# A fused five-block transformer forward on one core: the pre-attention norm of the last two token groups, moved from the end of the first feed-forward into the first steps of the attention

## Chip, core and metric

One core of one Trainium2 chip runs the whole program as a single launch. The metric is device time in microseconds; the kernel before takes 1751.86 us as the median of three runs (1751.22 to 1754.31).

Engine names: PE is TensorE, DVE is VectorE, ACT is ScalarE, POOL is GpSimd, SP is SyncE. Every engine works through its own list of instructions in order and waits on semaphores where a result of another engine is needed. PSUM is the accumulator memory of eight banks, SBUF the on-chip working memory of 128 partitions.

## What is computed

The input `x` has 8 batches of 512 tokens of 128 channels, 4096 rows in all. The reference, cut to its frame:

```python
x = x + 0.5 * L0_ffn(layernorm(x))          # gated feed-forward, hidden 384, dequantised int weights
x = x + L0_attn(layernorm(x))               # 16 heads of 64, relative bias, causal softmax, "@ Wp + bp"
x = x + 0.5 * L0_ffn(layernorm(x))
x = x + 0.5 * L1_moe(layernorm(x))          # 8 experts, top 2, capacity
x = x + L1_attn(layernorm(x))               # 16 heads of 8, slopes by distance
x = x + 0.5 * L1_moe(layernorm(x))
```

with `layernorm(x) = (x - mean) / sqrt(var + 1e-5)` over the 128 channels of a row. The change concerns the second of these layer norms, the one that stands ahead of the first attention.

## The kernel before

**Tiling.** The rows stay in SBUF as `x[128, 32, 128]`, 32 tiles of 128 rows. Four tiles are a group of 512 rows, and a group is one batch of the attention: 8 groups, 8 batches. All matmuls of the part in question are fp32 products made of three products of rounded halves (high and low parts), so each operand is stored as a high part (`...h`) and a low part (`...l`). `XTh` and `XTl` hold the normalised rows turned over (channels on the partitions), 512 columns for each group. The attention reads its input from there only.

**Layer norm** (`layer_norm`, lines 91 to 170) is a set of eight pieces that the engines' lists call one at a time:
- `stats` (DVE, L107): `bn_stats` for one tile; `start` (DVE, L114, L116): `bn_aggr` for each tile of a piece of rows, and variance plus epsilon in `ve`. A piece is 8 tiles, two groups, for the norm in question (`CUTS2`).
- `power` (POOL, L121): `rs = ve ** -0.5`; `newton` (DVE, L127 to L135): five small operations that refine it and give `rstd` and `shift`.
- `normalise` (ACT, L144): four activations, one for each tile of a group; `turn` (PE, L154): four transposes into a PSUM bank; `high` (ACT, L159) and `low` (DVE, L163): the high and low part into `XTh` and `XTl`.

**First feed-forward** (`first_ffn`). Loop over 8 groups `g`; in each, for three slices of the hidden size, the up and gate products, SiLU and product, then the down product of the group before and the residual add (`add`, DVE, L368). The norm ahead of the attention (`after`) runs some four groups behind in the same lists. For its groups 0 to 3 it lies between the matmuls of later groups; for groups 4 to 7 it comes at the end of the lists:

```python
after.turn(pe, GROUPS - 4)                       # PE
down(GROUPS - 1)
for g in range(GROUPS - 3, GROUPS):
    after.turn(pe, g)
```

POOL adds the attention's output bias `row` to the rows of a group once they have been normalised (`added`, L242). SP loads the weights, writes and reads back the skewed bias, and then fills two slot buffers and two tails in HBM with the tile `blank` (L211, L214; 18 transfers, counted by the semaphore `blanked`).

**Between two blocks** all engines meet at a barrier (for the first feed-forward line 200, for the attention line 788). Then each set of semaphores of the block is cleared by POOL, with a barrier of all engines behind it (`clear`, lines 71 and 72). The first feed-forward has four sets: two norms, its own, and that of the attention's constants. The attention has one.

**First attention** (`wide_attention`). 64 steps `n`, one for each pair of heads of each batch, 8 steps a batch; step `n` also finishes `m = n - 1`. The lists of one step, cut to what matters here:
- PE: query projection of `n + 1` into the bank `pm` (L807 to L809), scores of `n` (L818), transposes of the probabilities of `m` (L840), key projection of `n + 1` into `pm`, more scores and transposes, the values of unit `n + 3` into `pm` (L829 to L831), and the product of probabilities and values of `m` into `po` (L848). In steps 5, 9, 13, ... the output projection follows (L860).
- ACT: high part of the output of `m - 1` (L970), high part of the query of `n + 1` (L951), copies of transposes (L966), high part of the key, exponentials of `n` (L961), values (L956).
- DVE: reciprocal for head `a = 1` of `m` (L1032), low part of the output (L1042), low part of the query (L1015), copies of transposes (L1038), maxima with bias (L1025), the reciprocal for head `a = 0`.
- POOL: for each of the two heads `a`, four multiplications of the probabilities by the reciprocals, of widths 512, 384, 128 and 256 (L796). PE's transposes of `m` wait for them.

`pm` is used in turns within a step: query, key, values, and where there is one, the output projection. The output's halves lie in a ring of `RING = PART + 2 = 6` slots.

## Time and profile before

| what | value |
|---|---|
| median of three runs | 1751.86 us (1751.22 to 1754.31) |
| the profiled execution, its own time | 1751.62 us |
| its span, first to last instruction | 1749.6 us |
| mean granted TensorE clock | 0.925 |
| busy PE / DVE / ACT / POOL | 84% / 69% / 64% / 45% of the span |
| first feed-forward, to its last instruction | 0 to 98.2 us |
| exit and clears | 98.2 to 100.9 us |
| first attention, first matmul to last residual add | 100.9 to 779.5 us |
| exit and clear | 779.5 to 780.3 us |

How to read it: the shares are averages over blocks with different limits, and say nothing of the two exits. The profile was taken of one execution whose own time stands in the second line; what is read from it is set against that time. The clock is given as a share of the full 2.4 GHz; a row of a stretch shows 1.00, 0.50 (1.2 GHz) or a mixture of both.

### The profile page before, as it was taken

To read this page: it belongs to the slowest core of one execution; us is meant where nothing else is said; L and a number is where in the kernel's file an instruction comes from. 1 tells how busy PE (TensorE), PEld (TensorE's weight loads), DVE (VectorE), ACT (ScalarE), POOL (GpSimd) and SP (SyncE) were. 2 spreads that over 40 slices of the span, in tenths; PEclk is the share of its full clock that TensorE was granted. 3 is DMA by queue.
4 is the path that set the end of the run, shared out by engine and by line. 5 is a ranking of instruction groups with operands and counts; after the bars stand their busy time and mean duration, and the time that the engine had idled before them with its cause. 6 is when DMAs were issued, how large, how long until landed. Compare 5 with 4: busy or idle time off the path is not lost. (4 is left out here: it accounts for less than half of the span.)

```text
span 1749.6 us, 31534 instructions
## 1 busy us (share of the span) xinstructions
PE 1471.8 (84%) x10538; PEld 1090.6 (62%) x10538; DVE 1211.7 (69%) x4774; ACT 1115.9 (64%) x2673; POOL 793.0 (45%) x1104
## 2 busy tenths in 40 slices
PE   6869999999999999967830994799999999981895
PEld 5746666666666666646730993566666666651795
DVE  6747777777777777757650673699999999971452
ACT  5757777777777777745420341688888888860341
POOL 3435555555555555532545365111533453235365
PEclk9979999999999999998865997699999999995898
DMA  3900000000000000000102453000000000001452
GB/s 118 216 20 1 1 2 1 1 1 2 1 1 1 2 1 1 1 15 19 56 26 67 93 105 67 1 1 7 18 9 13 20 15 4 9 11 45 98 106 29
DMA packets 75937, 52.87 MB, mean 30 GB/s; under 512 B 6712, under 2 KB 69946, under 8 KB 75776
## 3 DMA queue, kind: packets, MB, share of 16 engines
q1 hardware_dynamic: 58784, 39.44, 8.2%
q0 software_dynamic: 15616, 10.23, 4.3%
q8 instruction: 85, 1.39, 0.3%
q10 hardware_dynamic: 1376, 1.18, 0.2%
q14 instruction: 76, 0.62, 0.1%
HBM read 28.25 MB, written 26.26 MB: 31 GB/s over the span
## 5 line engine op out<-in xcount | busy, mean ns | idle before, releaser
L796 POOL TENSOR_TENSOR a0prob<-a0prob,a0inv 128x512 f32<-128x512 f32 (+3 forms) x512 | 350.5, 720 | 320.8 <-DVE a0inv L1032 320.8
L961 ACT ACTIVATE a0prob<-a0prob,a0nm 128x512 f32<-128x512 f32 (+3 forms) x512 | 281.4, 552 | 20.1 <-DVE a0nm L1025 18.7
L1526 ACT ACTIVATE a1prob<-a1prob,a1nm 128x384 f32<-128x384 f32 (+3 forms) x512 | 252.2, 553 | 6.5 <-DVE a1nm L1633 5.3
L1633 DVE CUSTOM_DVE_ANT_0 a1prob<-a1ps,a1bias 128x256 f32<-128x256 f32 (+3 forms) x512 | 228.8, 485 | 14.4 <-issue 14.3
L1025 DVE CUSTOM_DVE_ANT_0 a0prob<-a0ps,a0bias 128x512 f32<-128x512 f32 (+3 forms) x512 | 230.5, 483 | 1.1 <-issue 1.1
L1352 PE MATMUL a1pt<-ident,a1prob 128*128 128x128 f32 x1280 | 198.4, 285 | 30.9 <-DVE a1PT L1642 21.1
L1352 PEld LDWEIGHTS a1pt<-ident,a1prob 128*128 128x128 f32 x1280 | 145.9, 144 | 72.4 <-DVE a1PT L1642 37.4
L840 PE MATMUL a0pt<-ident,a0prob 128*128 128x128 f32 x1280 | 180.1, 279 | 4.7 <-POOL a0prob L796 3.9
L840 PEld LDWEIGHTS a0pt<-ident,a0prob 128*128 128x128 f32 x1280 | 140.5, 141 | 48.4 <-POOL a0prob L796 17.4
L848 PE MATMUL a0pm<-a0PT,a0V 128*64 128x512 f32 (+3 forms) x1024 | 156.9, 442 | 0.0
L1038 DVE COPY a0PT<-a0pt 128x256 f32<-128x256 f32 (+1 forms) x256 | 136.9, 555 | 14.3 <-PE a0pt L840 14.2
L966 ACT ACTIVATE a0PT<-a0pt 128x512 f32<-128x512 f32 x128 | 74.9, 585 | 74.8 <-PE a0pt L840 74.8
L848 PEld LDWEIGHTS a0pm<-a0PT,a0V 128*64 128x64 f32 x1024 | 64.8, 136 | 90.1 <-issue 48.7
L1642 DVE COPY a1PT<-a1pt 128x512 f32<-128x512 f32 (+1 forms) x192 | 114.9, 598 | 6.7 <-PE a1pt L1352 4.0
L1533 ACT ACTIVATE a1PT<-a1pt 128x512 f32<-128x512 f32 x192 | 96.9, 522 | 32.1 <-PE a1pt L1352 28.3
L818 PE MATMUL a0ps<-a0Kh,a0Qh 64*128 64x512 f32 (+3 forms) x512 | 97.5, 376 | 0.7 <-DVE a0nm L1025 0.7
L961 ACT ACTIVATION_READ_ACCUMULATOR a0prob<-a0prob,a0nm 128x1 f32 x512 | 97.0, 189 | 0.0
L2312 POOL DMA_INDIRECT out_y<-m2res,m2token x40 | 61.8, 1545 | 59.1 <-DVE m2res L2470 45.2
L2312 POOL DMA_INDIRECT summed<-m1res,m1token x40 | 61.9, 1549 | 58.5 <-DVE m1res L2470 48.7
L2251 POOL DMA_INDIRECT slots<-m1rows,m1idx x64 | 63.5, 992 | 53.8 <-issue 26.4
L1032 DVE RECIPROCAL a0inv<-a0tot 128x4 f32<-128x4 f32 x128 | 22.2, 173 | 91.6 <-ACT a0prob L961 91.6
L1359 PE MATMUL a1pm<-a1PT,a1Vp 128*32 128x512 f32 (+3 forms) x1024 | 83.1, 439 | 1.1 <-DVE a1PT L1642 1.1
(408 smaller groups left out, 3555.6 us busy)
## 6 DMA issues: line engine op xcount, KB each, us to landing
m1w<-in_W SPq DMA_DIRECT2D x24, 256.0 KB, 3.5
m2w<-in_W SPq DMA_DIRECT2D x24, 256.0 KB, 3.6
slots<-blank SPq DMA_DIRECT2D x16, 330.0 KB, 8.1
m1in<-slots SPq DMA_DIRECT2D x8, 330.0 KB, 3.3
m2in<-slots SPq DMA_DIRECT2D x8, 330.0 KB, 3.6
skew<-a0rows SPq DMA_DIRECT2D x1, 2056.0 KB, 9.8
a0bias<-skew SPq DMA_DIRECT2D x1, 2048.0 KB, 8.4
summed<-x SPq DMA_DIRECT2D x8, 256.0 KB, 2.3
```

The source lines that it names most:

```text
L796: c = nc.gpsimd.tensor_tensor(s, s, inv[n % 2][a][:, i:i + 1].broadcast_to([P, (i + 1) * P]), ALU.mult)
L818: s = nc.tensor.matmul(bank[:, at:at + w], x_[p][r, q], y_[p][r, 0:w], start=(j == 0), stop=(j == 2))
L840: t = nc.tensor.transpose(pt[bank][:, o:o + P], prob[n % 2][a][:, at:at + P], ident[:])
L848: m = nc.tensor.matmul(po[a * d:(a + 1) * d, j * P:S], V[:, j, (h + a) * d:(h + a + 1) * d], PT[a][:, KEYS[j]:KEYS[j] + S - j * P], start= ...
L961: nc.scalar.activation(s, s, ACT.Exp, bias=negmax[n % 2][a][:, i:i + 1], scale=-1.0, accum_out=total[n % 2][a][:, i:i + 1]).then_inc(exp_o ...
L1025: nc.vector.tensor_tensor_reduce(out=prob[n % 2][a][:, START[i]:START[i] + w], in0=bank[:, at:at + w], in1=bias[:, n % PAIRS * 2 + a, S - ...
L1038: nc.vector.tensor_copy(PT[a][:, KEYS[j]:KEYS[j] + w], pt[k % 2][:, 0:w]).then_inc(td_ok, 1)
L1352: t = nc.tensor.transpose(bank[:, o:o + P], prob[n % 2][a][:, at:at + P], ident[:])
L1526: nc.scalar.activation(s, s, ACT.Exp, bias=negmax[n % 2][a][:, i:i + 1], scale=-1.0).then_inc(exp_ok, 1)
L1633: nc.vector.tensor_tensor_reduce(out=prob[n % 2][a][:, START[i]:START[i] + w], in0=bank[:, at:at + w], in1=bias[:, n % G4 * G4 + a, S - w: ...
L1642: nc.vector.tensor_copy(PT[a][:, KEYS[j]:KEYS[j] + w], pt[k % 2][:, 0:w]).then_inc(td_ok, 1)
L2312: nc.gpsimd.indirect_dma_start(sums, bass.IndirectOffsetOnAxis(ap=token[e % 2][:, j:j + 1], axis=0), res[e % 2][:, j, :], None, bounds_che ...
```

## The change

`EARLY = GROUPS - 2 = 6`. Groups 0 to 5 (batches 0 to 5) are normalised ahead of the attention as before. Groups 6 and 7 are normalised inside it:
- `layer_norm` for this norm is now made in `wide_constants`, with the tile `row`, and lives until the attention's end. So do its semaphores and one for the bias add: one set fewer is cleared at the exit of the feed-forward, two more at the attention's.
- Step 0: DVE takes the statistics of groups 6 and 7 and `start`, at the step's end. POOL's list begins with `power(3)`, ahead of all scaling. Step 1: DVE `newton(3)`, at the step's end.
- Step 2: ACT `normalise(6)`. It waits for the fills from `blank`, because the normalised rows of both groups go into that tile. Step 3: PE turns group 6 into `pm` (after the values have been copied out of it, ahead of the product of probabilities and values), ACT `high(6)` and `normalise(7)`, DVE `low(6)`. Step 4: the same for group 7, without a normalise. PE waits for `low` at the next step's start, before `pm` is used again.
- POOL adds the bias row to group 6 at the start of step 3 and to group 7 at the start of step 4.
- The ring of the output has 5 slots in place of 6.

The diff, cut to its core:

```diff
+EARLY = GROUPS - 2
...
-                after = layer_norm(ctx, f"{tag}m", CUTS2, lambda g: t2 if g < GROUPS - 1 else tp[0],
-                                   lambda g, j: xn2[:, g % 2, j, :], 2)
+                after = consts.norm
+                for g in range(EARLY):
+                    consts.bank[g], consts.rows[g] = t2, xn2[:, g % 2]
...
                         added(4)
                         added(5)
-                        after.power(pool, 3)
-                        added(6)
-                        added(7)
...
                         after.turn(pe, GROUPS - 4)
                         down(GROUPS - 1)
-                        for g in range(GROUPS - 3, GROUPS):
-                            after.turn(pe, g)
+                        after.turn(pe, EARLY - 1)
...
-                        for g in range(GROUPS - 4, GROUPS):
-                            after.high(act, g)
-                            if g + 1 < GROUPS:
-                                after.normalise(act, g + 1)
+                        after.high(act, EARLY - 2)
+                        after.normalise(act, EARLY - 1)
+                        after.high(act, EARLY - 1)
...
-                            dve.wait_ge(x_ok, g + 1)
-                            after.stats(dve, 4 * g, 4 * g + 4)
-                            if g % 2 == 1:
-                                after.start(dve, g // 2)
+                            if g < EARLY:
+                                dve.wait_ge(x_ok, g + 1)
+                                after.stats(dve, 4 * g, 4 * g + 4)
+                                if g % 2 == 1:
+                                    after.start(dve, g // 2)
...
                         add(GROUPS - 1)
-                        after.low(dve, GROUPS - 3)
-                        after.newton(dve, 3)
-                        after.low(dve, GROUPS - 2)
-                        after.low(dve, GROUPS - 1)
+                        after.low(dve, EARLY - 1)
...
+            row = sbuf(ctx, f"{tag}row", [P, C])
+            late = blank[:].rearrange("p j c -> p (j c)")[:, 0:4 * C].rearrange("p (j c) -> p j c", c=C)
+            consts.bank, consts.rows = {}, {g: late for g in range(EARLY, GROUPS)}
+            consts.norm = layer_norm(ctx, f"{tag}n", (0, 8, 16, 24, 32), lambda g: consts.bank[g],
+                                     lambda g, j: consts.rows[g][:, j, :], 2)
+            (consts.row_ok,) = sems(ctx, f"{tag}r", "row_ok")
+            def add_row(pool, g):
+                pool.wait_ge(consts.norm.xn_ok, g + 1)
+                r = x[:, g * 4:g * 4 + 4, :]
+                nc.gpsimd.tensor_tensor(r, r, row[:].unsqueeze(1).broadcast_to([P, 4, C]), ALU.add).then_inc(consts.row_ok, 1)
...
-            RING = PART + 2
+            RING = PART + 1
...
+                norm = consts.norm
+                for g in range(EARLY, GROUPS):
+                    consts.bank[g] = pm
+                def late_group(n):
+                    return {3: EARLY, 4: EARLY + 1}.get(n)
...
                     def _(pool):
+                        norm.power(pool, 3)
                         for n in range(STEPS):
+                            if late_group(n) is not None:
+                                consts.add_row(pool, late_group(n))
...
+                                if late_group(n - 1) is not None:
+                                    pe.wait_ge(norm.lo_ok, late_group(n - 1) + 1)
...
+                            if late_group(n) is not None:
+                                pe.wait_ge(vc_ok, units(n))
+                                norm.turn(pe, late_group(n))
...
+                            if late_group(n) is not None:
+                                norm.high(act, late_group(n))
+                            if late_group(n + 1) is not None:
+                                if n == 2:
+                                    act.wait_ge(blanked, 16 * (2 * E + 2))
+                                else:
+                                    act.wait_ge(norm.tp_ok, EARLY + 1)
+                                norm.normalise(act, late_group(n + 1))
...
                             if run:
                                 maximum(n, 1, 1)
+                            if n == 0:
+                                norm.stats(dve, 4 * EARLY, 4 * GROUPS)
+                                norm.start(dve, 3)
+                            if n == 1:
+                                norm.newton(dve, 3)
+                            if late_group(n) is not None:
+                                norm.low(dve, late_group(n))
```

How the instructions stand now. POOL's list across the exit of the feed-forward, before (`ISA` are the clears, L796 the scaling of step 0):

```order
L703 AFFINE_SELECT a0bias<-a0bias 128x16x128
L242 TENSOR_TENSOR x<-x,a0row 128x512 x2
L121 TENSOR_TENSOR f1mrs<-f1mve,half 128x8
L242 TENSOR_TENSOR x<-x,a0row 128x512 x2
L200 UNCONDITIONAL_BRANCH
L71 ISA x4
L789 UNCONDITIONAL_BRANCH
L796 TENSOR_TENSOR a0prob<-a0prob,a0inv 128x512
```

The same place of POOL's list in the changed kernel:

```order
L708 AFFINE_SELECT a0bias<-a0bias 128x16x128
L644 TENSOR_TENSOR x<-x,a0row 128x512 x2
L202 UNCONDITIONAL_BRANCH
L72 ISA x3
L802 UNCONDITIONAL_BRANCH
L122 TENSOR_TENSOR a0nrs<-a0nve,half 128x8
L812 TENSOR_TENSOR a0prob<-a0prob,a0inv 128x512
```

The power has moved past the exit and stands ahead of the first scaling, and there is one clear fewer.

ACT's list at the end of step 3 and the start of step 4, before (L961 exponentials, L970 high part of the output, L951 of the query):

```order
L956 ACTIVATE a0V<-a0pm 128x512
L961 ACTIVATE a0prob,a0tot<-a0prob,a0nm 128x384
L961 ACTIVATE a0prob,a0tot<-a0prob,a0nm 128x512
L961 ACTIVATE a0prob,a0tot<-a0prob,a0nm 128x384
L961 ACTIVATE a0prob,a0tot<-a0prob,a0nm 128x128
L961 ACTIVATE a0prob,a0tot<-a0prob,a0nm 128x256
L970 ACTIVATE a0OTh<-a0pm 128x512
L951 ACTIVATE a0Qh<-a0pm 128x512
```

The same place in the changed kernel:

```order
L977 ACTIVATE a0V<-a0pm 128x512
L982 ACTIVATE a0prob,a0tot<-a0prob,a0nm 128x384
L982 ACTIVATE a0prob,a0tot<-a0prob,a0nm 128x512
L982 ACTIVATE a0prob,a0tot<-a0prob,a0nm 128x384
L160 ACTIVATE XTh<-a0pm 128x512
L145 ACTIVATE blank<-x,a0nshift,a0nrstd 128x128 x4
L982 ACTIVATE a0prob,a0tot<-a0prob,a0nm 128x128
L982 ACTIVATE a0prob,a0tot<-a0prob,a0nm 128x256
L991 ACTIVATE a0OTh<-a0pm 128x512
L972 ACTIVATE a0Qh<-a0pm 128x512
```

One high part and four normalising activations have come in between the exponentials. In step 2 only the four activations come at this place, in step 4 only the high part.

DVE's list at the end of step 0 in the changed kernel (ISA are the maxima); before, the reciprocal L1061 stood right behind the last maximum:

```order
L1054 ISA a0prob,a0nm<-a0ps,a0bias 128x256
L1054 ISA a0nm 128x1
L108 BN_STATS a0nst<-x 128x6 x8
L115 BN_AGGR a0nmv<-a0nst 128x2 x8
L117 TENSOR_SCALAR a0nve<-a0nmv 128x8
L1061 RECIPROCAL a0inv<-a0tot 128x4
```

The statistics of eight tiles now stand between the last maximum of step 0 and the reciprocal.

## Rows read from the trace of the kernel before

**Rows 1.** Timeline, end of feed-forward: start, us, engine, line, op, [idle before <- releaser].
```profile
85.05 1.27 POOL L242 TENSOR_TENSOR x<-x,a0row 128x512 f32<-128x512 f32 x1 [1.69 <-ACT f1yn L144]
...
85.24 0.60 PE L154 MATMUL f1po<-ident,f1yn 128*128 128x128 f32 x4
85.44 0.69 DVE L368 SCALAR_TENSOR_TENSOR x<-f1po,x 128x512 f32<-128x512 f32 x1 [1.28 <-PE f1po L285]
...
85.88 0.60 ACT L159 ACTIVATE XTh<-f1po 128x512 fp32r<-128x512 f32 x1 [0.91 <-PE f1po L154]
86.16 0.87 DVE L107 BATCH_NORM_STATS2 f1mst<-x 128x6 f32<-128x128 f32 x4
...
88.00 1.65 POOL L121 TENSOR_TENSOR f1mrs<-f1mve,half 128x8 f32<-128x8 f32 x1 [1.68 <-DVE f1mve L116]
...
90.69 1.65 ACT L144 ACTIVATE f1yn<-x,f1mshift,f1mrstd 128x128 f32<-128x128 f32 x4 [4.21 <-DVE f1mshift L135]
...
97.50 0.69 DVE L163 TENSOR_TENSOR XTl<-f1tp,XTh 128x512 fp32r<-128x512 f32 x1 [2.64 <-ACT XTh L159]
100.88 0.76 PE L807 MATMUL a0pm<-XTh,a0Wh 128*128 128x512 f32 x1 [4.05 <-PEq L72]
```

**Rows 2.** Block exits, line 72 and line 200: sequencer instructions, durations ns, first to last start.
```profile
L72 POOLq EVENT_SEMAPHORE  x4: 17/17/17, 98.8 to 99.3; - x4
...
L72 POOLq EVENT_SEMAPHORE  x2: 17/17/17, 780.1 to 780.2; - x2
...
L200 SPq DRAIN  x1: 123/123/123, 86.8 to 86.8; - x1
```

**Rows 3.** Stretches: us, busy PE, PEld, DVE, ACT, POOL, then PEclk, DMA, GB/s.
```profile
90.00:91.00 1.00, 0.00 (x0) 0.00 (x0) 0.55 (x4) 0.32 (x1) 0.00 (x0) 1.00 0.53 158
91.50:92.00 0.50, 0.00 (x0) 0.00 (x0) 0.00 (x0) 0.50 (x3) 0.00 (x0) 0.50 0.00 0
...
104.00:105.00 1.00, 1.00 (x4) 0.84 (x3) 0.55 (x1) 0.43 (x2) 0.00 (x0) 0.65 0.00 0
...
115.00:116.00 1.00, 1.00 (x6) 0.73 (x6) 0.00 (x0) 1.00 (x5) 1.00 (x2) 0.50 0.00 0
...
121.00:122.00 1.00, 1.00 (x14) 1.00 (x12) 0.52 (x3) 0.36 (x2) 0.00 (x0) 0.62 0.00 0
```

**Rows 4.** Timeline, steps 0 to 2 of the attention, columns as in Rows 1.
```profile
113.55 0.50 PE L807 MATMUL a0pm<-XTh,a0Wh 128*128 128x512 f32 x1 [1.80 <-ACT a0V L956]
...
114.39 5.46 POOL L796 TENSOR_TENSOR a0prob<-a0prob,a0inv 128x512 f32<-128x512 f32 x8 [17.38 <-DVE a0inv L1032]
...
114.42 0.42 DVE L1025 CUSTOM_DVE_ANT_0 a0prob<-a0ps,a0bias 128x256 f32<-128x256 f32 x1
...
117.19 1.54 PE L840 MATMUL a0pt<-ident,a0prob 128*128 128x128 f32 x6 [0.64 <-POOL a0prob L796]
...
125.69 2.75 POOL L796 TENSOR_TENSOR a0prob<-a0prob,a0inv 128x512 f32<-128x512 f32 x4 [5.84 <-DVE a0inv L1032]
...
127.20 0.18 DVE L1032 RECIPROCAL a0inv<-a0tot 128x4 f32<-128x4 f32 x1 [1.05 <-ACT a0prob L961]
```

**Rows 5.** Timeline, VectorE beside GpSimd, first feed-forward, columns as in Rows 1.
```profile
7.82 1.52 POOL L121 TENSOR_TENSOR f1nrs<-f1nve,half 128x4 f32<-128x4 f32 x1 [0.43 <-DVE f1nve L116]
7.83 0.19 DVE L129 TENSOR_TENSOR f1nt<-f1nt,f1nve 128x4 f32<-128x4 f32 x1
...
59.70 4.71 POOL L699 TENSOR_TENSOR a0Wl<-a0w,a0Wh 128x1024 fp32r<-128x1024 f32 x2
...
62.13 2.30 DVE L129 TENSOR_TENSOR f1mt<-f1mt,f1mve 128x8 f32<-128x8 f32 x1
```

**Rows 6.** Timeline, a step of the attention where it begins, columns as in Rows 1.
```profile
155.76 0.60 ACT L970 ACTIVATE a0OTh<-a0pm 128x512 fp32r<-128x512 f32 x1
...
156.65 0.60 ACT L951 ACTIVATE a0Qh<-a0pm 128x512 fp32r<-128x512 f32 x1 [0.29 <-PE a0pm L809]
```

More of the change, by code:

```diff
@@ L168, in layer_norm @@
             parts.normalise, parts.low, parts.turn, parts.high = normalise, low, turn, high
-            parts.xn_ok, parts.lo_ok = xn_ok, lo_ok
+            parts.xn_ok, parts.tp_ok, parts.lo_ok = xn_ok, tp_ok, lo_ok
             return parts
         def first_ffn(tag, consts):
-            CUTS1, CUTS2 = (0, 4, 8, 16, 24, 32), (0, 8, 16, 24, 32)
+            CUTS1 = (0, 4, 8, 16, 24, 32)
             LOADS = (0, 4, 8, 16, 24, 32)
@@ L237, in added @@
                         def added(g):
-                            pool.wait_ge(after.xn_ok, g + 1)
                             prep.wait_row(pool)
-                            r = x[:, g * 4:g * 4 + 4, :]
-                            nc.gpsimd.tensor_tensor(r, r, prep.row[:].unsqueeze(1).broadcast_to([P, 4, C]),
-                                                    ALU.add).then_inc(row_ok, 1)
+                            consts.add_row(pool, g)
                         after.power(pool, 0)
@@ L640, in wide_constants @@
             bias = sbuf(ctx, f"{tag}bias", [P, H, S])
+            row = sbuf(ctx, f"{tag}row", [P, C])
[8 more added lines that the diff above has]
+                nc.gpsimd.tensor_tensor(r, r, row[:].unsqueeze(1).broadcast_to([P, 4, C]), ALU.add).then_inc(consts.row_ok, 1)
+            consts.add_row = add_row
             def prepare(pre):
                 w_sb = sbuf(pre, f"{tag}w", [P, 3, H * d])
-                row = sbuf(pre, f"{tag}row", [P, C])
                 rel = sbuf(pre, f"{tag}rel", [P, 33 * H])
```

## Prediction

> **What bounds the kernel now.** The program is a row of blocks, and the change touches the last part of the first feed-forward, the exit behind it, the first five steps of the first attention and the exit behind that. So I read the timeline across the first exit, then the exits, the granted clock, and the start of the attention.
>
> The tail is a serial chain that no matmul covers. TensorE ends its last useful work, the transposes of group 5, at 85.84 (85.24 + 0.60). The last residual add ends at 86.13. Behind it run statistics, the power on GpSimd, the Newton step, and twice normalise, transpose, high part, low part. The last low part ends at 98.19, and the attention's first matmul starts at 100.88 [rows 1]. This stretch is bound by latency: every engine is mostly idle.
>
> In the attention each engine works through its own order, and the step is a ring: TensorE projects, ScalarE copies the high part, VectorE makes the low part, TensorE goes on. Slack is small: ScalarE waits 0.29 for TensorE in front of the query's high part [rows 6]. GpSimd has room later on, but in step 0 it is on the path: its first half of the softmax scaling starts at 114.39 and TensorE's transposes wait for its end, until 117.19 [rows 4].
>
> **What the shortened tail gives.** The statistics, power, Newton step and groups 6 and 7 leave. What ends last is then the low part of group 5: its high part ends at 86.48, so the low part runs from 86.50 for 0.69 to 87.19 [rows 1]. Next in line are GpSimd's bias add, which ends at 86.32 [rows 1], and SyncE, which reaches the exit at 86.8 and is through within 0.12 [rows 2]; both are earlier, by 0.3 at the least. Gain: 98.19 - 87.19 = **11.00**.
>
> The exit clears one set of semaphores fewer (order: four rows of ISA, now three). Each clear has two GpSimd semaphore events. Four such events, two clears, start between 98.8 and 99.3, which gives about **0.47** for one [rows 2]. The attention thus starts at 100.88 - 11.47 = 89.41.
>
> **What the attention pays.** I write its times as in the trace of before, and add delays.
>
> 1. *Step 0, the power at the head of GpSimd's order.* VectorE's last maximum of step 0 ends at 114.84 [rows 4]. Behind it now come eight statistics, eight aggregates and one add. With four statistics this took 1.84 (86.16 to 88.00, up to the start of the power) [rows 1]; four more at 0.87 / 4 with some overlap make it 2.64. The power starts at 117.5, not before, and takes 1.65 for eight columns [rows 1]. Everything that GpSimd scales is queued behind it. Its first half therefore starts at 119.15 in place of 114.39 [rows 4], and TensorE, which has nothing else to do, resumes at 121.95: **4.76**. Bounds: 3.9 if the statistics overlap better and the power is quicker, 5.3 if the clock below is unlucky.
>
> 2. *Step 1, the Newton step.* Five small VectorE operations, four of them with two SBUF inputs, come where VectorE was idle for 1.05 [rows 4]; undisturbed they would fit. But GpSimd starts a half at 125.69, and it lasts 2.75 [rows 4]. During a wide GpSimd multiply or subtract such an operation was held up: one took 2.30 and ended with GpSimd's second instruction at 64.4 [rows 5]. If the four are held by one instruction of the half each, the reciprocal moves from 127.20 to 128.45, by 1.25. Small waits of VectorE behind it take up some; I take **0.6**, between 0 and 1.25. The Trainium skill ("SBUF — State Buffer", Who interferes with whom) says that a VectorE instruction with two SBUF inputs and a GpSimd instruction that reads SBUF exclude each other for the whole instruction. Against this stands a row: beside the power, which reads SBUF as well, a Newton operation took 0.19 and ended inside the power's 1.52 [rows 5]. By the rule this term is 0.6, by that row 0; I side with the rule, since the softmax scaling resembles the wide subtract and not the power.
>
> 3. *Step 2, normalise of group 6.* Four activations, 1.65 together [rows 1], stand ahead of ScalarE's last two exponentials of step 2. They push the high part of the output and that of the next query, and with it the query's low part, for which TensorE waits. The 0.29 of slack is used up first [rows 6]: **1.36**.
>
> 4. *Step 3.* High part of group 6 and normalise of group 7: 0.60 + 1.65 - 0.29 = **1.96**. TensorE's four transposes (0.60 [rows 1], less once pipelined) lie inside this, since ScalarE is later anyway.
>
> 5. *Step 4.* High part of group 7: 0.60 - 0.29 = 0.31; TensorE also waits now for the low part and has four more transposes, so I take **0.5**.
> Bounds of 3 to 5 together: 0 if slack that I don't see takes them, 5.2 if nothing does and the transposes count; I take 3.82, near the upper end, because the ring has no idle engine at this point but for the 0.29.
>
> 6. *The attention's exit.* Three clears where there was one [rows 2]: 2 x 0.47 = **0.94**.
>
> At nothing: the two bias adds of GpSimd (1.27 each), covered by its idle time between halves (5.84 ahead of one [rows 4]); without that cover they would delay a half by 1.27 each. The ring for the output of one slot fewer: no slot is written before the projection that reads it, at least one step earlier. The wait for the fills from the blank tile: the transfers are over by 91.5 [rows 3], long before step 2. No transfer is moved.
>
> **The clock, taken as equal.** With TensorE idle from 85.84, the granted clock was 1.00 until 91 and 0.50 (1.2 of 2.4 GHz) after it [rows 3]. The attention began cold and was back at full between 104 and 105: some 3.9 of work at half speed, worth about 1.9. Now the idle stretch is 3.6 long and not 15. It fell a second time at 115, behind a gap of 1.80 and little work [rows 3, 4], so 3.6 may well be enough; I count the fall as before. In step 1 TensorE resumes cold in both cases: before from 117.19 to some 121.8, about 4.6 at half speed, a cost of 2.3 [rows 3, 4]. The longer stall may shift this by 0.5 either way.
>
> **Sum.** Gains 11.00 + 0.47 = 11.47. Costs 4.76 + 0.6 + 1.36 + 1.96 + 0.5 + 0.94 = 10.12. Net -1.35. The profiled execution, 1751.62, becomes 1750.3; it lies 0.24 under the median of 1751.86, and the median becomes **1750.5**. From the bounds alone this case spans 1748.0 to 1752.5.
>
> **Rivals.**
> - *The start stays warm.* If the clock holds through the 3.6 of idle, another 1.9 is gained: 1748.6. For it: the clock held for 5.2 before it fell at 91. Against it: the fall at 115.
> - *The ring absorbs the inserted work of steps 2 to 4.* Then 3.82 is not paid: 1746.7. For it: GpSimd and ScalarE are both partly idle. Against it: VectorE and TensorE wait for ScalarE at the step's start, and the 0.29 is all that is seen.
> - *Slower: the clock falls again in steps 3 and 4.* The insertions leave TensorE waiting 1.4 to 2.0 at a step's start; the fall at 115 followed a gap of 1.80. Each fall costs 2.3, as in step 1. One makes 1752.8, two 1755.1, slower than before. It decides when a gap with its neighbours becomes as empty as the one ahead of 113.55. Against it: in steps 3 and 4 the work around the gap is dense.
> - *The exit is not passed at 87.2.* If some engine's start is held until the fills are done (DMA share 0.53 between 90 and 91, 0.00 from 91.5 [rows 3]), the attention starts 2.1 later: 1752.6. Against it: nothing at the exit waits for them in the code.
>
> **Numbers.** Forecast 50%, warm start 19%, absorbed 12%, clock falls again 12%, held by the fills 7%. A measurement of this kernel can tell some 0.2%, 3.5 us, from no change; the borders are 1748.4 and 1755.4. Faster by more than that: nearly all of the absorbed case (11), somewhat under half of the warm one (8), the lower edge of the forecast (7), with something for gains that I don't see: 0.28. Slower: two falls, a late start together with one, and the upper edges: 0.11. Within: 0.61. The range that leaves out 2 in 10 reaches from just above the absorbed case to below two falls: 1746.8 to 1754.3.
>
> **What would show it.** In the changed profile: the first attention matmul near 89.4; GpSimd's power starting some 16.6 after it (117.5 - 100.88) and its first scaling 1.65 later; the transposes of step 1 waiting for GpSimd for nearly 5; in step 1 Newton operations longer than 0.3; steps 2 to 4 longer by 1.4, 2.0 and 0.5 than before; the attention's exit 0.9 longer; the granted clock low near the start and in step 1. The prediction is wrong if the attention as a whole takes less than 6 more than before, or more than 12 more, or if the start comes later than 91.

## The result, and the profile after

The changed kernel took 1745.43 us (median of 16 executions, 1741.34 to 1749.62) against 1751.25 us (16 executions, 1743.7 to 1754.31): a ratio of 0.9972, 95% interval 0.996 to 0.9984. That is 4.9 us less, more than the 0.2% that the prediction called measurable; 1750.5 was forecast, 1746.8 to 1754.3 given as the range, so the median lies 1.4 us below it. The profiled execution took 1747.63 us (span 1745.9, mean granted clock 0.926), 2.2 over its own median.

The end of the feed-forward and the attention's start in the timeline after (start, us, engine, line, op, what ended the idle time); they answer to [rows 1]:

```profile
85.06 1.27 POOL L644 TENSOR_TENSOR x<-x,a0row 128x512 f32<-128x512 f32 x1 [1.69 <-ACT f1yn L145]
...
85.81 0.60 ACT L160 ACTIVATE XTh<-f1po 128x512 fp32r<-128x512 f32 x1 [0.90 <-PE f1po L155]
86.45 0.69 DVE L164 TENSOR_TENSOR XTl<-f1po,XTh 128x512 fp32r<-128x512 f32 x1 [0.38 <-ACT XTh L160]
...
88.88 0.77 PE L823 MATMUL a0pm<-XTh,a0Wh 128*128 128x512 f32 x1 [3.10 <-PEq L73]
```

The tail ends with the low part of group 5, at 87.14, and the attention starts 12.00 earlier (100.88 to 88.88). 11.05 of this is the tail. The other 0.95 is the exit, 2.69 before and 1.74 now. Behind it stand SyncE's waits at the first exit and the semaphore events at it; two for each clear [rows 2]:

```profile
SPq L73 <- PEq L73: 1.2, 3, 0.4
```
```profile
L73 POOLq EVENT_SEMAPHORE  x6: 17/17/17, 87.7 to 88.7; - x6
```

Steps 0 to 2 of the attention, timeline after, answering to [rows 4]:

```profile
103.82 0.50 PE L834 MATMUL a0ps<-a0Kh,a0Qh 64*128 64x512 f32 x2 [0.39 <-DVE a0nm L1054]
103.88 1.43 DVE L108 BATCH_NORM_STATS2 a0nst<-x 128x6 f32<-128x128 f32 x7
...
106.03 0.17 DVE L117 TENSOR_SCALAR a0nve<-a0nmv 128x8 f32<-128x8 f32 x1
...
106.28 1.65 POOL L122 TENSOR_TENSOR a0nrs<-a0nve,half 128x8 f32<-128x8 f32 x1 [19.95 <-DVE a0nve L117]
107.89 4.54 POOL L812 TENSOR_TENSOR a0prob<-a0prob,a0inv 128x512 f32<-128x512 f32 x6
...
110.70 1.54 PE L856 MATMUL a0pt<-ident,a0prob 128*128 128x128 f32 x6 [5.92 <-POOL a0prob L812]
```
```profile
119.12 2.76 POOL L812 TENSOR_TENSOR a0prob<-a0prob,a0inv 128x512 f32<-128x512 f32 x4 [5.77 <-DVE a0inv L1061]
```
```profile
119.50 0.69 DVE L128 TENSOR_TENSOR a0nt<-a0nrs 128x8 f32<-128x8 f32 x1
120.22 0.75 DVE L130 TENSOR_TENSOR a0nt<-a0nt,a0nve 128x8 f32<-128x8 f32 x1
121.00 0.33 DVE L132 TENSOR_SCALAR a0nt<-a0nt 128x8 f32<-128x8 f32 x1
121.37 0.53 DVE L134 TENSOR_TENSOR a0nrstd<-a0nrs,a0nt 128x8 f32<-128x8 f32 x1
```

TensorE stands idle for 5.92 in step 1 and is released by GpSimd. Its scaling waits behind the power, and the power behind the statistics. At the end of step 1 the Newton operations take 0.33 to 0.75 each beside GpSimd's scaling. In step 2 the four normalise activations stand between two exponentials, and TensorE later waits 0.90 for the low part of the query:

```profile
129.75 1.64 ACT L145 ACTIVATE blank<-x,a0nshift,a0nrstd 128x128 f32<-128x128 f32 x4
```
```profile
134.12 0.50 PE L823 MATMUL a0pm<-XTh,a0Wh 128*128 128x512 f32 x1 [0.90 <-DVE a0Ql L1044]
```

At the other end, the last add ends at 778.09 and VectorE begins the second feed-forward 2.29 later; before it was 0.86:

```profile
780.38 0.87 DVE L108 BATCH_NORM_STATS2 f2nst<-x 128x6 f32<-128x128 f32 x4 [2.29 <-PEq L73]
```

**Where the time went.** Each row is one profile. The table is worked out from the starts of instructions in each timeline; project(k, 0) is the projection of the query of step k and project(k, 1) that of its key, each taken where its first matmul starts; "step n" runs from the start of project(n + 1, 0) to the next, "last" from step 62 to the last add's start (step 0, 7.4 in all, and steps 60 and 61, 21.7, are left out), "exit" from there to the second feed-forward's first matmul, "rest" from that to the start of the last instruction. An asterisk marks a fall of the granted clock in the first feed-forward or in the last steps that not all executions show; the start of the attention, step 1 and "rest" have falls in them in nearly every one. The seven edited kernels are described in the next section.

| profile | first matmul | to step 0 | step 1 | 2 | 3 | 4 | 5 | steps 6 to 59 | last | exit | rest |
|---|---|---|---|---|---|---|---|---|---|---|---|
| before | 100.88 | 5.28 | 13.48 | 9.53 | 9.55 | 9.53 | 12.26 | 556.36 | 32.79 | 7.05 | 963.68 |
| before, second | 100.84 | 5.84 | 13.77 | 9.54 | 9.55 | 9.53 | 12.24 | 556.41 | 35.07* | 7.05 | 962.41 |
| before, third | 102.42* | 5.52 | 13.59 | 9.53 | 9.55 | 9.53 | 12.26 | 556.31 | 35.03* | 7.06 | 965.25 |
| after | 88.88 | 6.19 | 17.99 | 10.10 | 11.36 | 11.19 | 12.21 | 555.19 | 35.21* | 8.49 | 959.94 |
| after, second | 88.89 | 3.48 | 17.42 | 10.10 | 11.35 | 11.19 | 12.25 | 555.45 | 34.37* | 8.49 | 959.79 |
| after, third | 90.39* | 6.17 | 17.97 | 10.11 | 11.34 | 11.19 | 12.22 | 555.07 | 35.27* | 8.48 | 959.92 |
| before, ring of 5 | 102.44* | 5.56 | 13.61 | 9.53 | 9.53 | 9.53 | 12.27 | 555.92 | 35.25* | 7.06 | 962.11 |
| before, ring of 5 and unused buffer | 100.77 | 5.44 | 13.53 | 9.55 | 9.54 | 9.53 | 12.25 | 555.11 | 33.93* | 7.05 | 955.16 |
| power behind scaling | 90.47* | 6.36 | 11.58 | 10.10 | 11.34 | 11.19 | 12.22 | 555.45 | 34.97* | 8.48 | 962.83 |
| one clear | 88.85 | 4.89 | 17.32 | 10.09 | 11.35 | 11.18 | 12.24 | 555.02 | 32.76 | 7.48 | 963.11 |
| normalise in the waits | 88.83 | 5.00 | 17.34 | 10.10 | 10.72 | 10.70 | 12.22 | 555.02 | 33.78* | 8.52 | 962.65 |
| Newton moved | 90.47* | 6.38 | 18.12 | 10.23 | 11.49 | 11.18 | 12.24 | 555.02 | 35.21* | 8.48 | 963.96 |
| all four | 88.94 | 5.10 | 13.45 | 10.24 | 10.45 | 10.44 | 12.25 | 555.45 | 33.99* | 7.48 | 960.97 |

### The profile page after: what moved, and what is told of

The parts are those of the page before. It is cut to its first block and busy times, and to the rows that moved or that the text cites. A ratio compares the mean times of both kernels' runs of the same rounds, so it can differ in the third digit from the quotient of the medians.

```text
span 1745.9 us, 31547 instructions
## 1 busy us (share of the span) xinstructions
PE 1471.1 (84%) x10538; PEld 1089.6 (62%) x10538; DVE 1211.2 (69%) x4774; ACT 1116.0 (64%) x2673; POOL 792.6 (45%) x1104
## 3 DMA queue, kind: packets, MB, share of 16 engines
q0 software_dynamic: 15616, 10.23, 4.2%
## 5 line engine op out<-in xcount | busy, mean ns | idle before, releaser
L1061 DVE RECIPROCAL a0inv<-a0tot 128x4 f32<-128x4 f32 x128 | 22.1, 173 | 90.7 <-ACT a0prob L982 90.7
```

## The experiments

Totals of one kernel spread over 8 us and more (1741.34 to 1753.74 for the changed one in all its executions), so a step of one or two microseconds is read from the records and the total only bears it out. Ratios are to the kernel before.

**The power behind step 0's scaling.**

```diff
                     def _(pool):
-                        norm.power(pool, 3)
                         for n in range(STEPS):
...
                                 c.then_inc(norm_ok, 1)
+                            if n == 0:
+                                norm.power(pool, 3)
```

> The changed kernel, with the power of the last two batches put behind step 0's scaling in GpSimd's order instead of ahead of it. Theory (the wait at the head of GpSimd's order holds step 0's scaling, and step 1's transposes behind it, by 4.6 us): the scaling starts right after inverse(0,0), TensorE's first transposes of step 1 wait about 1.3 us instead of 5.9, the second project of step 1 begins 8.2 us sooner relative to nothing but itself, that is, step 2 starts 4.6 us sooner after the attention's first matmul than in the changed kernel (31.6 -> 27.0 us), and the total falls by about 4.6 us to 1740.8. Rival (the first steps wait for the clock and for ScalarE anyhow, the wait is only moved): step 2 starts under 1.5 us sooner and the total stays within 1.5 us of 1745.4.

Ratio 0.9949 (0.9935 to 0.9964), median 1743.42. Timeline of this kernel, steps 0 and 1:

```profile
105.07 2.75 POOL L811 TENSOR_TENSOR a0prob<-a0prob,a0inv 128x512 f32<-128x512 f32 x4 [17.16 <-DVE a0inv L1062]
...
107.88 0.87 PE L857 MATMUL a0pt<-ident,a0prob 128*128 128x128 f32 x6 [1.33 <-POOL a0prob L811]
...
110.84 1.65 POOL L122 TENSOR_TENSOR a0nrs<-a0nve,half 128x8 f32<-128x8 f32 x1
```

TensorE's wait is 1.33 in place of 5.92, a difference of 4.59. Step 1 takes 11.58 where the changed kernel takes 17.99; the first matmul to step 2 takes 25.3 in place of 31.6. So more than 4.6 went, because in this execution the clock didn't fall in step 1 (granted 1.00 from 96.6 us to the last steps). The clean pair are two later kernels, both with Newton moved and with one 6.8 us fall there: 18.12 with the power at the head, 13.45 with it behind, a difference of 4.67. The theory holds for the wait; the rival (a wait only moved) is out. The median is 2.6 over the 1740.8 that I expected.

**One clear in place of three at the attention's end.** The norm's and row_ok's semaphores join the set that the attention clears:

```diff
-            nc.clear_and_free_semaphores(made)
+            nc.clear_and_free_semaphores(made + list(last))
...
-                 ...) = sems(ctx, tag, *names)
+                 ...) = sems(ctx, tag, *names, last=joined)
```

> The changed kernel, with the semaphores of the norm and of row_ok cleared in the attention's own clear: one clear and one barrier at its end instead of three. Theory (each clear with its barrier costs 0.5 to 0.7 us at the exit): from the end of the last add of the attention to the second feed-forward's first instruction 0.9 us as in the kernel before instead of 2.3, total -1.4 us (1744.0). Rival (the exit waits for something else, for instance the second feed-forward's own first work): the exit stays above 1.8 us and the total doesn't move.

VectorE's first work behind the exit in the timeline of this kernel:

```profile
774.73 0.87 DVE L113 BATCH_NORM_STATS2 f2nst<-x 128x6 f32<-128x128 f32 x4 [1.29 <-PEq L75]
```

The wait is 1.29, against 2.29 with three clears and 0.86 before: two clears with their barriers cost 1.0. The remaining 0.43 stays, though only one clear is left. Some 0.3 of it lies at the attention's own barrier ahead of the clear, where GpSimd's two events are 0.37 apart (0.08 before), and 0.1 in the clear itself (GpSimd's drain took 0.17 and its clear instruction 0.20, before 0.09 and 0.15); why the barrier takes longer stays open. The ratio, 0.9984 (0.9971 to 0.9998), cannot show 1 us; the median was 1747.28 where I expected 1744.0.

**The kernel before with a ring of 5.** The steps from the sixth on are 0.02 shorter on average in the changed kernel, although no work of these steps changed.

```diff
-            RING = PART + 2
+            RING = PART + 1
```

> The kernel before with one edit of the change alone: the ring of attention outputs has 5 places instead of 6. In the changed kernel each attention step from the sixth on is 0.02 to 0.04 us shorter than before, 1.2 us in all. If that comes from the ring (its addresses or those behind it): steps 6 to 63 are here 1.0 to 1.4 us shorter in sum than in the kernel before, total -1.2 us. If it comes from the other buffers that moved, or is how one execution differs from another: steps 6 to 63 take the same time within 0.4 us and the total stays within 0.2%. A ring that is too short would make TensorE wait for the projection: then steps become longer, which I don't expect.

Steps 6 to 59 took 555.92, 0.44 less than before and not 1.1. Ratio 0.9992 (0.998 to 1.0004). That is one profile, and it lies between theory and rival: the ring alone seems to give a part.

**A ring of 5 and an unused buffer.** The change also puts the norm's small buffers and the bias row, 2,176 bytes a partition, ahead of the attention's own. Here an unused buffer takes their place:

```diff
+            pad = sbuf(ctx, f"{tag}pad", [P, 544])
...
-            RING = PART + 2
+            RING = PART + 1
```

> The kernel before with a ring of 5 and an unused buffer of 2,176 bytes a partition behind the attention's constants, which is what the change's norm and row take there: every buffer of the attention then lies at the address that it has in the changed kernel, and no work differs from the kernel before. So far steps 6 to 60 took 556.35 and 556.42 us before, 555.92 with the ring of 5 alone, 555.02 to 555.45 in six kernels with the change. Theory (the addresses of the buffers make the matmuls of the scores a few ns shorter): 555.0 to 555.5 us, and the project-to-add part of the total 1.1 us less than in the kernel before; in the ratio that is lost in the noise (0.9985 to 1.0005). Rival (it is the moved work or the semaphores' numbers, not the addresses): 555.9 us or more, as with the ring alone.

Steps 6 to 59 took 555.11, as after the change (555.02 to 555.45 in eight profiles). The busy time of the score matmuls on TensorE between 400 and 700 us, before and then with the pad (us, PE busy, PEld busy, PEclk, DMA, GB/s):

```profile
400.00:700.00 300.00, 71.53 (x696) 51.41 (x696) 1.00 0.01 1
```
```profile
400.00:700.00 300.00, 70.85 (x696) 51.07 (x696) 1.00 0.01 1
```

And the durations of the first of their three products (shortest, median, longest ns), before, with the pad, after:

```profile
L818 PE MATMUL a0ps<-a0Kh,a0Qh x232: 217/386/502, 404.3 to 696.8; 64*128 64x512 f32 x29, 64*128 64x384 f32 x29, 64*128 64x128 f32 x29, 64*128 64x256 f32 x29
```
```profile
L820 PE MATMUL a0ps<-a0Kh,a0Qh x232: 217/385/496, 403.9 to 695.7; 64*128 64x512 f32 x29, 64*128 64x384 f32 x29, 64*128 64x128 f32 x29, 64*128 64x256 f32 x29
```
```profile
L834 PE MATMUL a0ps<-a0Kh,a0Qh x232: 217/385/496, 401.2 to 693.0; 64*128 64x512 f32 x29, 64*128 64x384 f32 x29, 64*128 64x128 f32 x29, 64*128 64x256 f32 x29
```

With the attention's buffers at the changed kernel's addresses the same matmuls are as short as in it, to the nanosecond in these three numbers against its first profile (its second has 217/384/493). So about 1.1 us of the result comes from where buffers lie, and none of it from the moved work. Ratio 0.9989 (0.998 to 0.9999). Which buffer matters, and why, stays open.

**Normalise in ScalarE's waits.** It leaves the end of steps 2 and 3; two rows go ahead of, two behind the copy of the turned probabilities in the next step:

```diff
+                            if late_group(n) is not None:
...
+                                norm.normalise(act, late_group(n), (0, 1))
                             if m >= 0:
                                 turned(m, 0)
+                            if late_group(n) is not None:
+                                norm.normalise(act, late_group(n), (2, 3))
...
-                            if late_group(n + 1) is not None:
...
-                                norm.normalise(act, late_group(n + 1))
```

> The changed kernel, with the late normalise taken from behind the exponentials at the end of steps 2 and 3 and put, two rows at a time, ahead of and behind ScalarE's copy of the turned probabilities in steps 3 and 4, where ScalarE waits 1.1 and 0.7 us for TensorE. Theory (the 1.6 us of normalise stand on the chain of exponentials, reciprocal, Ql and the next project; elsewhere they are mostly hidden): step 2 to 4 together (start of step 2 to start of step 5) fall from 32.6 us to 30.2 to 31.2, total -1.4 to -2.4 us. Rival (the transposes, the high and the low part are what lengthens these steps, or the copies wait for the normalise instead): under 0.6 us less, total unchanged.

ScalarE in step 3, timeline of this kernel:

```profile
130.17 0.87 ACT L145 ACTIVATE blank<-x,a0nshift,a0nrstd 128x128 f32<-128x128 f32 x2
131.37 0.60 ACT L988 ACTIVATE a0PT<-a0pt 128x512 f32<-128x512 f32 x1 [0.33 <-PE a0pt L857]
131.86 0.87 ACT L145 ACTIVATE blank<-x,a0nshift,a0nrstd 128x128 f32<-128x128 f32 x2
```

The first two rows fit in the wait, which falls to 0.33; the second two push the high part of K back. Steps 3 and 4 fall to 10.72 and 10.70 from 11.36 and 11.19, together 1.13, which is 0.3 short of the expected least. A late group still costs 1.2 a step. 0.56 of it is its transposes on TensorE. Some 0.5 is that TensorE's last transposes of the probabilities end later: TensorE waits 0.16 for a copy of ScalarE that comes some 0.5 late, as all does that stands behind the second two rows on ScalarE. The last 0.1 goes with a wait of 0.22 for the group's low part, which reads the bank that the next project writes (timeline of this kernel, TensorE at the end of step 3 and the start of step 4):

```profile
135.72 0.66 PE L857 MATMUL a0pt<-ident,a0prob 128*128 128x128 f32 x4 [0.16 <-ACT a0PT L988]
...
139.40 0.47 PE L824 MATMUL a0pm<-XTh,a0Wh 128*128 128x512 f32 x1 [0.22 <-DVE XTl L165]
```

Ratio 0.9974 (0.9965 to 0.9983). The gain lies between theory and rival, and each holds in part.

**Newton where GpSimd is idle.** `norm.newton(dve, 3)` goes from the end of step 1 into step 2, ahead of `low(n + 1, 1)`.

> The changed kernel, with the five Newton operations taken from the end of step 1 and put into step 2, ahead of the low part of the next K, where GpSimd has nothing to scale. Theory (an operation of VectorE on 128x8 takes 0.33 to 0.75 us only while GpSimd writes a wide product, because the two share a path; 0.17 us without): the five operations last 0.15 to 0.25 us each and about 0.9 us from the first to the last instead of 2.5; VectorE waits 0.2 to 0.7 us for ScalarE there, so 0.2 to 0.7 us of it lands on the step; steps 1 and 2 together (start of step 2's transposes aside) fall by 0.3 to 0.6 us in the records. Rival (the operations are slow by themselves, each waits for the one before it through a semaphore): they keep 0.33 to 0.75 us each wherever they stand, and step 2 gets as long as step 1 gets short.

VectorE in step 2, timeline of this kernel, the second to fourth of the five operations:

```profile
126.56 0.17 DVE L130 TENSOR_TENSOR a0nt<-a0nt,a0nve 128x8 f32<-128x8 f32 x1
126.76 0.17 DVE L132 TENSOR_SCALAR a0nt<-a0nt 128x8 f32<-128x8 f32 x1
126.97 0.17 DVE L134 TENSOR_TENSOR a0nrstd<-a0nrs,a0nt 128x8 f32<-128x8 f32 x1
```

Away from GpSimd's product the same three take 0.17 each, not 0.75, 0.33 and 0.53; the first begins 0.3 before GpSimd's last product ends and takes 0.32, and all five last 1.1. They are held up by GpSimd and not slow by themselves. But nothing is gained: step 2 is 10.23 (10.10 before the edit) and step 3 11.49 (11.36), because VectorE has no room in the middle of step 2. Project(3, 1) comes 2.42 behind the step's start in place of 2.96, and what follows takes 7.81 in place of 7.14. The first half of the theory holds, the gain doesn't. Ratio 0.9974 (0.996 to 0.9989).

**All four together**, with the late high part ahead of the last long exponential:

> The changed kernel with four edits together: the power behind step 0's scaling, one clear instead of three, the late normalise in ScalarE's two waits (with the high part ahead of the last long exponential), and Newton in step 2. Theory (the costs of the move are separate waits and add up): -4.6 for the power with, as its run showed, one fall of the clock fewer, -1.0 for the clears, -1.2 to -1.6 for normalise and the high part, -0.3 to -0.5 for Newton: 7 to 8 us under the changed kernel, 1737.5 to 1738.5 us, and steps 3 and 4 each 10.3 to 10.7 us long. Rival (they stand beside one another on the same path, so that one gained shows the next): 4 us under the changed kernel, about 1741.5 us, no better than with the power alone.

Ratio 0.993 (0.9915 to 0.9944), median 1739.57: faster than both kernels. Step 1 13.45, steps 2 to 4 10.24, 10.45 and 10.44, exit 7.48: 7.1 less than the changed kernel in its first profile, or 4.5 + 1.7 + 1.0 for power, steps 3 and 4, and clears, less 0.1 for Newton. The costs add up; the median is 1 us over what I expected. Against the edit of the normalise alone, steps 3 and 4 are another 0.3 shorter each, with the high part moved.

**Both kernels again, unedited.**

> The kernel before, unchanged, for another profile. Theory (between executions of one kernel TensorE's clock falls at different places: the falls near 69 us, in the last steps of the attention and in the second feed-forward come and go, at 1.6 us for one of 3.4 us, and about 2.3 us for one of 6.8 us): this profile differs from the first one by one to three falls, the time by these prices within 1 us, and steps 6 to 60 take 556.0 to 556.6 us as in the first profile. Rival (the falls belong to the kernel, so that the changed kernel's are part of the change): the same falls at the same instructions.

> The changed kernel, unchanged, for another profile and five more times beside the edited ones. Theory: ratio 0.996 to 0.998 again; steps 6 to 60 take 554.9 to 555.5 us, that is 1.1 us under the kernel before, in this execution too, since the four kernels with the change have all shown it so far (555.0 to 555.5); the fall in the last steps of the attention may or may not be there. Rival (the shorter steps are how an execution of one chip differs from another's): 556 us or more.

> The kernel before, unchanged, for a third profile. Theory (falls of TensorE's clock come and go between executions of one kernel, but TensorE is slow at the attention's start in each one of the kernel before, for 13.7 to 17.1 us in the profiles so far, and in the changed kernel for 0 to 6.8 us): the clock is down again when the first matmul begins near 100.8 us, and falls again in step 1; from the attention's first matmul to step 0's project 5.3 to 5.9 us, step 1 13.4 to 13.8 us. Rival (the start is free too): the attention starts warm in this one, project(1, 0) 3.5 us behind the first matmul.

> The changed kernel, unchanged, for a third profile. Theory: the first matmul near 88.9 us (1.6 more, if the clock falls near 69 us in the first feed-forward), step 1 17.3 to 18.1 us, steps 2 to 5 10.1, 11.35, 11.2 and 12.2 us, steps 6 to 60 555.0 to 555.5 us; the start of the attention at full clock or not, the falls of the last steps and of the second feed-forward free, which makes the span 1740 to 1752 us. Rival (the lengths of the steps differ between executions as the falls do): one of steps 2 to 5 off by over 0.2 us without a fall in it.

Ratios of the second copies: 0.9998 (0.9988 to 1.0007) for the kernel before, 0.9979 (0.9967 to 0.9992) for the changed one. The third copies are single executions, 1757.37 and 1749.12. The table above shows what repeats, to 0.02 in steps 2 to 4, and what doesn't. The steps came out as expected in all four profiles. The falls did so only in part: four of them (near 768, 1205, 1316 and 1432 us) stand in one of the first two profiles of the kernel before and not in the other, where I had expected one to three. Stretches of the second profile of the changed kernel (us, busy PE, PEld, DVE, ACT, POOL, PEclk, DMA, GB/s), the attention's start and a part of its last steps:

```profile
89.00:91.00 2.00, 2.00 (x9) 1.66 (x10) 0.51 (x1) 1.06 (x2) 0.00 (x0) 1.00 0.35 103
...
763.50:766.00 2.50, 2.50 (x10) 0.94 (x10) 1.12 (x2) 0.00 (x0) 0.00 (x0) 0.50 0.02 7
```

The same at the start of the second profile of the kernel before, and of the first profile of the changed one:

```profile
101.00:103.00 2.00, 2.00 (x5) 1.61 (x6) 0.00 (x0) 0.50 (x1) 0.00 (x0) 0.50 0.00 0
```
```profile
90.00:91.00 1.00, 1.00 (x4) 0.81 (x3) 0.00 (x0) 0.47 (x1) 0.00 (x0) 0.50 0.02 8
```

The changed kernel started cold (granted clock 0.50) in two executions and warm (1.00) in one; the kernel before started cold in all three. From the first matmul to step 0 it took 6.17 and 6.19 cold and 3.48 warm, 2.7 less. In the eight profiles with the moved work, the edited ones with them, the clock was at 0.50 around the attention's start for 6.8 us in four (6.2 to 6.4 to step 0), for 3.4 us in three (4.9 to 5.1), and not at all in one. A fall near 69 us in the first feed-forward costs 1.5 to 1.6 (88.88 to 90.39, 100.84 to 102.42); it was there in two of five profiles with the old work (the three of the kernel before and the two with a ring of 5) and in three of eight with the moved work. The "last" stretch is 32.8 without a fall (twice), 33.8 to 34.4 with one of 3.4 us and 35.0 to 35.3 with one of 6.8 us; its mean is 34.4 in both sets. The "rest" runs from 955.2 to 965.3 with the falls in it and has the same mean in both sets, 961.7, although the first two profiles differ by 3.7 there.

## Why the prediction was right or wrong, point by point

It was wrong in the number, by 5.1 us at the median. Its chain of causes stood. What failed is that it put the later steps at nothing (they gave 1.1), that it priced both exits wrong by 0.5, which by luck cancel, and that it took the clock as equal (worth some 0.7); the sizes of the delays inside the attention were 0.6 too high in sum. Some 2 us of the first comparison stay unexplained.

- *Tail, 11.00.* Measured 11.05. Right, with group 5's low part as what ends last.
- *One clear fewer, 0.47.* **Mis-sized**: 0.95. I read the price from a cut that held the events of the first two clears [rows 2]. The whole exit of the kernel before has eight events over 1.9 us, and one of SyncE's four waits there is 0.9 long:

```profile
L72 POOLq EVENT_SEMAPHORE  x8: 17/17/17, 98.8 to 100.7; - x8
```
```profile
SPq L72 <- PEq L72: 2.1, 4, 0.9
```

  Second event to second event, the second and third clear took 0.48 and 0.44 in both kernels (98.86, 99.34, 99.78; after 87.80, 88.28, 88.72). The fourth, which only the kernel before has, took 0.94, to 100.72: GpSimd began it at 100.23, some 0.4 late. Why it began late stays open.
- *Power at the head of GpSimd's order, 4.76.* Right: 4.59 by TensorE's wait, 4.67 by the pair of experiments. From the start of project(1, 1) to that of project(2, 1) it is 14.56 or 14.57 in all six profiles with the power at the head and 9.97 in the three of the kernel before, 4.59 again. Statistics and aggregates run from 103.7 to 106.0 as told. The power starts 17.4 behind the first matmul, where I had 16.6, as this execution's start was 0.9 longer (6.19 against 5.28).
- *Newton, 0.6.* Measured 0.57 on step 2 (9.53 to 10.10), and the operations exceed 0.3 beside the scaling, 0.17 away from it. Each of the first four ends within 0.03 us of the end of one of GpSimd's four products, as told. The Trainium skill ("SBUF — State Buffer", Who interferes with whom) says that a VectorE instruction with two SBUF inputs contends with a GpSimd instruction that reads SBUF; the 0.69, 0.75 and 0.53 agree. TENSOR_SCALAR, with one input, was held too, 0.33 against 0.17.
- *Steps 2 to 4, 1.36 + 1.96 + 0.5 = 3.82.* Measured 1.81 + 1.66 - 0.04 = 3.43 in the table's steps 3, 4 and 5. The table cuts at the query's projection; ScalarE's delay arrives at the key's, project(k, 1). Cut there (123.42, 134.12, 145.32, 155.48, before 129.45, 138.99, 148.53, 158.07), the three delays are 1.16, 1.66 and 0.63, and can be set against the three terms. The first two were 0.2 and 0.3 too high, the third 0.1 too low, and the waits were those of the prediction. TensorE waits for the query's low part, 0.90 in step 3 (above) and 0.78 in step 4, so that group 6's transposes lie inside ScalarE's delay. In step 5 it is ScalarE that waits for TensorE, so that group 7's high part is covered and its four transposes (0.56) and the wait for its low part (0.22) are what counts. Timeline after, steps 4 and 5:

```profile
145.32 0.50 PE L823 MATMUL a0pm<-XTh,a0Wh 128*128 128x512 f32 x1 [0.78 <-DVE a0Ql L1044]
...
154.06 0.60 ACT L972 ACTIVATE a0Qh<-a0pm 128x512 fp32r<-128x512 f32 x1 [0.47 <-PE a0pm L825]
```

  The rival of absorbed work is out.
- *Exit, 0.94.* **Mis-sized** the other way: 1.43, of which the two clears are 1.0. That this error and that of the first exit cancel is luck.
- *No work of the later steps changes, so nothing there.* **The missing term**: 1.1 us over steps 6 to 59 (556.36 before, 555.24 after, means of three profiles each), from the buffers' addresses, as the unused buffer showed. I had costed the smaller ring at nothing by asking only whether a slot comes free in time.
- *Clock taken as equal.* Wrong for a single pair of executions, and by some 0.7 on average. From the first matmul to the start of step 2 the five profiles with the old work took 26.2 to 27.0, mean 26.5; the six with the power at the head 28.3 to 31.9, mean 30.4. That is 3.9 more, where the wait behind the power alone is 4.6. The other falls give the same means in both sets. Of the rivals, the warm start came true in one of three executions, worth 2.7 against a cold one of the same kernel and 1.8 to 2.4 against the kernel before, where I had 1.9; the fall in steps 3 and 4 in none of them. The fills held nothing: the start came at 88.88.
- *The range.* The bounds that I gave term by term add up to costs of 4.84 to 12.69 and so to 1745.2 to 1753.1, not to the 1748.0 to 1752.5 that I wrote from them. The attention as a whole takes 7.4 more (680.5 before, 687.9 after, means of three profiles each), inside the 6 to 12 that I named.

With the clock left out, the measured terms give -12.00 + 4.6 + 0.57 + 3.43 + 1.43 - 1.1 = -3.1, against the -1.35 of the forecast. So 1.7 of the 5.1 are errors of the sum. With the clock as the profiles had it on average, 3.9 in place of 4.6, it is -3.8, which makes 2.4. As ratios the two sums are 0.9982 and 0.9978, inside the interval of both comparisons (0.996 to 0.9984 and 0.9967 to 0.9992). Another 0.6 is that the kernel before had a median of 1751.25 beside the changed one, not 1751.86. The second comparison (1751.49 against 1747.67, a difference of 3.8) is thereby accounted for, though the 3.9 is a mean over few and uneven profiles; at the first comparison, a difference of 5.8, some 2 us remain. No stretch of the thirteen profiles shows a difference that would carry them. Whether the first comparison happened on favourable executions stays open.

## What to carry to other kernels

When work moves into a covered stage, its price is set by what is queued behind it on each engine: here one 1.65 us instruction at the head of GpSimd's order cost 4.6, and behind one step's scaling it cost nothing that shows. Count every clear and barrier that a split of a stage makes, at 0.4 to 0.95 us each here, and join them. And when an edit changes the sizes or the order of allocations, compare an untouched stretch of the program before giving the difference to the edit.

## What the runs showed that I had not expected

- An unused buffer of 2,176 bytes a partition and a ring shorter by one slot made 54 attention steps 1.2 us shorter (556.36 to 555.11) in sum; the longest score matmul went from 502 to 496 ns.
- The moments of the clock's falls are no property of the kernel: the same program had its last attention steps at full clock in one execution and with 6.8 us at 1.2 GHz in two others, and the stretch behind the second exit ran from 962.4 to 965.3 in three executions.
- A VectorE operation of 8 columns took 0.17 us alone and up to 0.75 beside GpSimd's wide product.
